# Attention and expert block: another order of SP's transfers, and four constant products in each tile

## The diff under test

SP's order within a step `s` is another one: the store of the shift of pair `s - 1` stays first, and the last of the four reads of `skew` for pair `s`, which used to end the step before, comes right behind it; the first write to `skew` of the next pair now stands ahead of the second load of operands. In front of the third unit (`u == 2`) of each tile of pass 2, PE forms four products of constants with 256 columns into the bank that the unit itself overwrites. The 32 such products ahead of the very first unit stay.

```diff
             def step(s):
                 if has_pair(s - 1):
                     store_shift(s - 1)
+                if has_pair(s) and s > 0:
+                    read_skew(s, NC - 1)
                 if has_pair(s + 2):
                     load_pass1(s + 2)
                 if has_pair(s + 1):
+                    write_skew(s + 1, 0)
                     load_pass2(s + 1)
-                for c in range(NC):
-                    if has_pair(s + 1):
+                    read_skew(s + 1, 0)
+                if has_pair(s - 2):
+                    store_acc(s - 2)
+                if has_pair(s + 1):
+                    load_values(s + 1)
+                    for c in range(1, NC):
                         write_skew(s + 1, c)
-                        read_skew(s + 1, c)
-                    if c == 0:
-                        if has_pair(s - 2):
-                            store_acc(s - 2)
-                        if has_pair(s + 1):
-                            load_values(s + 1)
+                        if c < NC - 1:
+                            read_skew(s + 1, c)
+                if 2 <= s < 2 + B:
+                    sp.dma_start(x_rows[s - 2, :, E:XR], turns).then_inc(turned, 16)
...
-            def fill_array(s, t):
-
-                ones = ident[:, :].bitcast(BF16)
-                free_ring(RING[("exp", s, t, 0)])
-                for _ in range(FILLS):
-                    pe.matmul(ps_ring[RING[("exp", s, t, 0)] % 3][:, 0:RB], ones[:, 0:P], ones, start=True, stop=True)
+            def fill_array(s, t, u, many):
+
+                ones, unit = ident[:, :].bitcast(BF16), RING[("exp", s, t, u)]
+                free_ring(unit)
+                for _ in range(many):
+                    pe.matmul(ps_ring[unit % 3][:, 0:RB], ones[:, 0:P], ones, start=True, stop=True)
...
                     if (s, t) == (1, LAG):
-                        fill_array(s, t)
+                        fill_array(s, t, 0, FIRST_FILLS)
                     for u in range(4):
                         win = has_exp(s, t) and has_win(*block_of(s, t), u)
                         if has_exp(s, t):
+                            if u == 2:
+                                fill_array(s, t, u, FILLS)
                             pass2_open(s, t, u)
...
-FILLS = 32
+FIRST_FILLS = 32
+FILLS = 4
```

More of the change, by code:

```diff
@@ L215, in _ @@
                 step(s)
-                if 2 <= s < 2 + B:
-                    sp.dma_start(x_rows[s - 2, :, E:XR], turns).then_inc(turned, 16)
             sp.wait_ge(acc_stored, 16 * NC * NH)
```

## The computation

```python
b, l, e = q.shape                                   # 4, 2048, 256; h = 16, d = 16, K = 64
qkv = q @ in_proj_weight.T + in_proj_bias
qh, kh, vh = ...                                    # (b, h, l, d)
qh = qh / math.sqrt(d)
scores = jnp.einsum('bhid,bhjd->bhij', qh, kh)
pos = jnp.arange(l)
rel = jnp.clip(pos[None, :] - pos[:, None], -K, K) + K
bias_r = jnp.einsum('bhid,rd->bhir', qh, rel_pe)
bias = jnp.take_along_axis(bias_r, jnp.broadcast_to(rel[None, None], (b, h, l, l)), axis=-1)
attn = jax.nn.softmax(scores + bias, axis=-1)
out = jnp.einsum('bhij,bhjd->bhid', attn, vh)
return out.transpose(0, 2, 1, 3).reshape(b, l, e) @ out_w.T + out_b
```

## Where the time went without the edit

| quantity | value |
|---|---|
| time, median of 3 runs | 5263.26 us (5193.75 to 5295.96) |
| profiled execution | 5261.15 us |
| its span | 5259.4 us |
| PE busy | 4551.8 us (87%) |
| DVE busy | 2952.6 us (56%) |
| ACT busy | 2863.8 us (54%) |
| POOL busy | 800.3 us (15%) |
| mean granted TensorE clock | 0.741 |
| attention, first and last store of the shift | 475.5 us, 4556.3 us |

### Profiler output for the unedited kernel

The page is one execution under the profiler, slowest core; times in us unless marked ns, Lnnn a source line. Parts: engine busy times, 40 slices in busy tenths (PEclk is TensorE's granted clock), DMA queues, the critical chain, the costliest instruction groups (busy, mean ns, idle before and its releaser), DMA issues. The chain is left out here.

```text
span 5259.4 us, 84908 instructions
## 1 busy us (share of the span) xinstructions
PE 4551.8 (87%) x33339; PEld 2318.1 (44%) x33340; DVE 2952.6 (56%) x4409; ACT 2863.8 (54%) x5420; POOL 800.3 (15%) x693
## 2 busy tenths in 40 slices
PE   7517989999999999999999999999999999955484
PEld 4304444444444444444444444444444444444363
DVE  3215665656655666446546666666465655446544
ACT  4312665657665666446646666666476656710153
POOL 0000110111111111111101111111111111122375
PEclk8856786779876877557758788877587757976697
DMA  6665454445444444424434445444344444163255
GB/s 202 206 174 128 114 138 100 108 102 122 113 105 104 113 117 98 105 75 110 102 91 111 105 114 121 116 105 112 85 109 104 106 104 98 32 211 125 63 132 128
DMA packets 427067, 605.86 MB, mean 115 GB/s; under 512 B 33120, under 2 KB 373696, under 8 KB 406208
## 3 DMA queue, kind: packets, MB, share of 16 engines
q1 hardware_dynamic: 392352, 559.76, 42.4%
q0 software_dynamic: 13312, 20.98, 2.2%
q10 hardware_dynamic: 21024, 19.93, 1.2%
HBM read 358.49 MB, written 245.21 MB: 115 GB/s over the span
## 5 line engine op out<-in xcount | busy, mean ns | idle before, releaser
L258 ACT ACTIVATE a_probs<-a_ps_ring 128x512 f32<-128x512 f32 x4096 | 2295.1, 596 | 1541.2 <-PE a_ps_ring L384 1392.0
L322 DVE CUSTOM_DVE_ANT_1 a_s_win<-a_ps_b,a_bias_win 128x1024 f32<-128x1024 f32 x960 | 1175.9, 1225 | 939.8 <-PE a_ps_b L354 939.2
L316 DVE TENSOR_REDUCE a_maxima<-a_ps_a 128x1 f32<-128x1024 f32 x1024 | 1252.9, 1224 | 705.8 <-PE a_ps_a L354 630.1
L436 PE MATMUL a_ps_acc<-a_probs,a_v_head 128*17 128x256 f32 x16384 | 1615.6, 474 | 0.4 <-ACT a_probs L258 0.4
L384 PE MATMUL a_ps_ring<-a_q_st,a_ka 50*128 50x512 f32 (+3 forms) x2304 | 1058.9, 517 | 198.8 <-DMA a_q_st<-a_shift_lo 192.3
L234 POOL TENSOR_TENSOR a_s_win<-a_s_win,a_neg_max 128x1024 f32<-128x1024 f32 (+2 forms) x320 | 488.0, 1547 | 3625.4 <-DVE a_neg_max L331 3625.4
L384 PE MATMUL a_ps_ring<-a_q_st,a_kb 50*128 50x512 f32 (+3 forms) x2048 | 839.0, 465 | 0.0
L384 PEld LDWEIGHTS a_ps_ring<-a_q_st,a_ka 50*128 50x128 f32 x2304 | 486.0, 240 | 791.9 <-ACT a_probs L258 440.0
L354 PE MATMUL a_ps_a<-a_ka,a_q_st 48*128 48x512 f32 (+3 forms) x1664 | 752.7, 526 | 25.5 <-DVE a_maxima L316 25.4
L354 PE MATMUL a_ps_b<-a_kb,a_q_st 48*128 48x256 f32 (+3 forms) x1664 | 709.4, 436 | 0.8 <-DVE a_maxima L322 0.5
L384 PEld LDWEIGHTS a_ps_ring<-a_q_st,a_kb 50*128 50x128 f32 x2048 | 411.8, 223 | 481.2 <-ACT a_probs L258 293.8
(11 more groups left out here) (204 smaller groups left out, 2951.0 us busy)
## 6 DMA issues: line engine op xcount, KB each, us to landing
between_skew<-a_bias_rows SPq DMA_DIRECT2D x256, 512.0 KB, 6.5
a_bias_win<-between_skew SPq DMA_DIRECT2D x128, 512.0 KB, 4.1
a_bias_win<-between_skew SPq DMA_DIRECT2D x128, 384.0 KB, 3.7
a_ka<-between_ka_parts SPq DMA_DIRECT2D x128, 272.0 KB
a_q_st<-between_q_parts SPq DMA_DIRECT2D x128, 256.0 KB
a_kb<-between_kb_parts SPq DMA_DIRECT2D x128, 256.0 KB
a_ka<-between_ka_parts SPq DMA_DIRECT2D x128, 136.0 KB
between_q_parts<-p_parts SPq DMA_DIRECT2D x32, 512.0 KB
```

Source lines behind the costliest of these rows:

```text
L258: act.activation(probs[:, 4 * (n % 2) + c, :], ps_ring[unit % 3][:, :], ACT.Exp).then_inc(ring_used, 1)
L316: dve.tensor_reduce(maxima[buf][:, t, 0:1], ps_a[:, :], AX.X, ALU.max).then_inc(max_a, 1)
L322: dve.tensor_tensor_reduce(out=kept, in0=ps_b[:, :].rearrange("p (a w) -> p a w", a=2), in1=bias_win[:, 0:t + 2:t + 1, :], scale=1.0, scal ...
L436: last = pe.matmul(ps_acc[32 * c:32 * c + VW, cols], v_head[r % SLOTS][:, n, :], probs[:, 4 * (n % 2) + c, cols], start=n == 0 and half == ...
```

## Expected

TensorE at its granted clock bounds the attention stage: 3,380 us of tiles, some 50 us for last products, 475 us ahead and 690 us behind make about 4,595 us; 95 us for slow tiles gives 4,690 us, range 4,480 to 5,060 us.

## Timing with the edit

New time over old: 0.9042, so faster.

The changed kernel takes 4724.82 us (median of 3 runs, 4721.15 to 4737.14) against 5263.26 us (5193.75 to 5295.96): a ratio of 0.9042, 95% interval 0.8895 to 0.919. In all sections a ratio is taken of the means of fast runs alone, and a run over 1.5% longer than the fastest of its kernel (here the one of 5295.96 us) isn't among them, so it need not be the quotient of the two medians. The forecast was 4,690 us, from 4,480 to 5,060 us.

What follows compares the result with a forecast made beforehand.

Steps and rivals of the forecast that it cites:

- What bounds the stage: Attention stage: TensorE at its granted clock sets the pace, 2.86 us a tile at 1.00 and 5.09 us at 0.50.
- The waits throw the clock back: Attention stage: every clock fall looked at came with a PE wait for the shift; such waits total 192.3 us.
- The order takes the waits away: SP's queue: the shift's store can issue once the split is done, some 8 us earlier, so the waits go.
- What the products are for: Pass 2 tiles: four added products keep the array active; they cost 0.44 or 0.88 us a tile.
- The sizes: Attention stage at 1.00 throughout: 1,024 tiles of 2.86 + 0.44 = 3.30 us take 3,380 us.
- the 95 us set aside for tiles at 0.50: Attention stage: some 36 tiles left at 0.50, at 2.67 us extra each, add 95 us.
- The way to slower: Attention stage: half the tiles stay at 0.50 for a reason other than waits, about 5,745 us; slower by over 2%: 0.09.

## Looking back

### Why the prediction was right, and which step of it failed

The change made the kernel faster by 538 us because PE's clock stays at 2.4 GHz in the attention stage, where it had spent some 2,120 us at 1.2 GHz, and because its waits of 192 us for the rows of the shift are gone; the step of a pair of batch and head (16 tiles) takes 83.4 us at 1.2 GHz and 48.2 us at 2.4 GHz, 56.3 us with the four products. The mean granted clock went from 0.741 to 0.937. The forecast said so, and 4,690 us was near the 4,724.8 us measured. It had the weight of the two parts the wrong way round: alone, the products give 9.1% and the new order 6.3%.

**What bounds the stage: right.** The forecast took TensorE at its clock as the pace, with 2.86 us a tile at 1.00 and 5.09 us at 0.50. The stage did go by PE: nearly every step takes 56.3 us in the changed kernel, at 1.00, with PE busy in all of 270 us looked at.

**The waits throw the clock back: held up, in all runs.** The forecast tied each fall to a wait for the shift's rows. In the kernel before and in five of the six kernels run for this study there are 99 falls behind the first step, 27 of them in the kernel before, and each has a wait of PE for a shift row beside it. The changed kernel has no such wait and no fall, nor has the sixth, with narrower products, behind its first step. That is a strong association and not a proof: no run took the waits away without products.

**The order takes the waits away: this step failed.** The forecast reasoned that a store issued 8 us earlier covers the wait that it looked at (7 us), and that the clock then has nothing to throw it back. With SP's new order alone, without the products, the kernel took 4,954.5 us, only 6.3% less than before, with 28 waits (90.0 us), and the clock was at 0.78. The error was to look at one late store, not at SP's pace. SP's queue goes round in 52 to 54 us on average in the new order (56.9 us in the old), since its reads of the skewed bias wait until their writes have landed, while PE at 1.00 without products needs 48.2 us. PE gets ahead again and again. Starting pass 2 two tiles later, on top of the new order, left 20 waits (72.2 us) and took 4,805.2 us: slack lessens the waits, but doesn't cure a difference of pace.

**What the products are for: priced as a cost alone, in fact the larger part of the gain.** The forecast had half a sentence for them, that they keep the array active, and no term for it in its sum. Alone, with SP's old order, they gave 9.1% (4,805.1 us). They do two things. They lengthen PE's step to 56.3 us, about SP's old round and beyond its new ones (49 to 56 us): with the new order no wait is left at all. And they bring the clock back early: behind a fall the kernel stays at 0.50 for a mean of 9 us with four products, 24 to 31 us with two, and 67 us with none (the order alone), where it is still 59 us behind the waits that were as short as those with four. Products with 32 output rows in place of 128 do both as well (4,643.4 us with the new order; falls of 9 us with the old), so the width of the output made little difference here. With the products in place the order adds less: from the first to the last store it is 3,542.1 us with it and 3,614.1 us without, 72 us, as it puts SP's round under PE's step. The two ratios, 0.9042 and 0.9086, lie within each other's intervals, though the times themselves don't meet (4,721 to 4,737 us against 4,788 to 4,806 us); the traces show the difference (36.2 us of waits and eight short falls against none).

**The sizes.** Two terms were too small. The undisturbed tile is 48.2 / 16 = 3.01 us and not 2.86 us; counting DVE's instructions in 60 us was too coarse. The four products cost (56.3 - 48.2) / 16 = 0.51 us a tile and not 0.44 us. So 1,008 tiles in 63 steps took 3,542 us where the sum had 3,380 us for 1,024. Against these 162 us stand the 95 us set aside for tiles at 0.50, of which none were left, 26 us less behind the stage and 12 us less ahead of it. The total missed by 35 us, in part because errors cancelled.

**The way to slower.** It was put at 5,745 us for half of the tiles at 0.50. By the forecast's own prices, 512 such tiles at 2.67 us on top of 4,595 us are some 5,960 us; 5,745 us stands for about 430, near the 24 steps (some 390 tiles) of the kernel before. It needed a cause of the low clock other than the waits. There is one, in part: a wait stands at the start of each fall, but how long it lasts depends on what PE does afterwards (a mean of 67 us without products, 9 us with four). Without products PE was busy all the time and still stayed at 0.50 for 201, 198 and 297 us after single waits. The products remove that too, so this way led to faster.

The Trainium skill, "TensorE: Matmul & The Clock Gate", Part 1: The HAM clock gate, puts it so that the throttled state is the default and activity releases it. The trace agrees as far as the direction goes: added products shorten a mean stay at 0.50 from 67 to 9 us. But in the kernel before PE was busy for 270.00 us of 270 and the clock stayed at 0.50 all the while; there the measurement decides.

Left open: why this kernel's own products seldom bring the clock back and four small ones do. The two differ in operands, shapes and spacing all at once, and of these only the rows of the output were varied; nor was SP's queue split, so what the kernel does with neither waits nor products was not measured.

### What to carry to other kernels

Where the granted clock swings between its levels, look for the wait ahead of each fall and price it by the stretch that follows, not by its own length: 1.4 us of waiting was followed by 201 us at half speed. Compare the pace of each queue with the step of the engine it feeds at full clock; if the queue is slower (some 52 us against 48.2 us), neither an earlier store nor more slack cures it, and a step padded to about the queue's round can be faster than a shorter one that stalls. Pad by as little as does it: two products a tile (4,565 us, one run) beat four (4,725 us) here.

### What the runs showed of the hardware that was not expected

- A PE that the profile shows fully busy stayed at 0.50 for up to 297 us; four constant products of 256 columns in each tile, 0.5 us of work at 1.00, cut the mean stay from 67 to 9 us.
- The length of a wait said little of the stay at 0.50 behind it: 9.8 us of waiting were followed by 10 us, 1.4 us by 201 us.
- Products with 32 output rows kept or regained the clock about as well as those with 128 (a mean stay of 9 us in both), and cost less: a step of 54.9 us in place of 56.3 us.
